# Causal mask as a TensorE matmul in the last head, and even weights for its projection pieces

**Profiler page.** The page is one execution under the profiler, slowest core; times in us unless marked ns, Lnnn a source line. Parts: engine busy times, 40 slices in busy tenths (PEclk is TensorE's granted clock), DMA queues, the critical chain, the costliest instruction groups (busy, mean ns, idle before and its releaser), DMA issues.

```text
span 1758.3 us, 35497 instructions; the slowest of 8 cores (1736.3 to 1758.3 us)
## 1 busy us (share of the span) xinstructions
PE 1664.3 (95%) x11565; PEld 1023.0 (58%) x11752; DVE 744.1 (42%) x1703; ACT 553.2 (31%) x1072; POOL 259.6 (15%) x339
## 2 busy tenths in 40 slices
PE   4799999988999999999999999999999999999995
PEld 1333466665666566656666466665666566665664
DVE  0468744552433343333343334333434343333555
ACT  2355123332232332333232323232323222322333
POOL 2001101120111211120111211111111211111001
PEclk9899999998999999999999999999999999999998
DMA  9994525866765956696766956678655956569546
GB/s 147 171 174 63 61 45 94 119 97 99 109 90 90 137 83 99 95 110 94 118 84 85 137 88 97 94 101 118 97 87 90 138 81 109 86 95 124 89 90 114
DMA packets 443391, 180.25 MB, mean 103 GB/s; under 512 B 316368, under 2 KB 440400, under 8 KB 440656
## 3 DMA queue, kind: packets, MB, share of 16 engines
q0 software_dynamic: 115824, 85.55, 37.6%
q1 hardware_dynamic: 327392, 92.42, 32.3%
HBM read 154.35 MB, written 16.78 MB: 97 GB/s over the span
## 4 chain that ended last, share of the span: by engine, by line
PE 82%; DMA 10%; issue 3%; DVE 2%; ACT 1%; SPq 1%; POOL 0%; another core or an unknown queue 0%; DVEq 0%; ACTq 0%; POOLq 0%
PE pj L560 41%; PE pj L572 24%; PE Ob L737 6%; DMA pp<-pp 6%; PE S L725 5%; DMA ws<-w 2%; PE S L637 2%; PE S L560 2%; DMA ws<-wf 1%; DMA out<-gt 1%; PE Ob L560 1%; SPq L1112 1%; ACT pp L1009 1%; PE pj L578 1%; DVE negm L888 1%
## 5 line engine op out<-in xcount | busy, mean ns | idle before, releaser
L560 PE MATMUL pj<-xn,ws 128*128 128x512 bf16 x3753 | 869.4, 380 | 34.9 <-DMA ws<-w 28.7
L560 PEld LDWEIGHTS pj<-xn,ws 128*128 128x128 bf16 x3872 | 371.6, 98 | 446.9 <-issue 43.0
L1009 ACT ACTIVATE pp<-S,negm 128x1024 bf16<-128x1024 f32 (+2 forms) x378 | 323.6, 859 | 703.6 <-DVE negm L892 377.4
L572 PE MATMUL pj<-ws,xn 128*128 128x256 bf16 x4096 | 482.9, 274 | 12.0 <-DMA ws<-wf 10.8
L572 PEld LDWEIGHTS pj<-ws,xn 128*128 128x128 bf16 x4096 | 398.7, 98 | 78.7 <-issue 14.1
L888 DVE TENSOR_REDUCE negm<-S 128x1 f32<-128x1024 f32 (+2 forms) x378 | 342.6, 908 | 171.7 <-PE S L725 143.9
L1077 POOL DMA_DIRECT2D gt<-xsel x128 | 110.6, 864 | 879.7 <-DVE gt L916 753.5
L916 DVE SCALAR_TENSOR_TENSOR gt<-Ob,rcp,gt 128x128 f32<-128x128 f32 x256 | 89.8, 351 | 270.6 <-PE Ob L737 237.0
L737 PE MATMUL Ob<-vt,pp 128*128 128x128 bf16 x2176 | 166.0, 221 | 26.4 <-DMA pp<-pp 19.4
L737 PEld LDWEIGHTS Ob<-vt,pp 128*128 128x128 bf16 x2176 | 142.2, 98 | 72.3 <-issue 38.7
L898 DVE SCALAR_TENSOR_TENSOR gt<-gt,pj 128x256 f32<-128x256 f32 x128 | 53.9, 421 | 291.5 <-ACT gt L1019 291.2
(11 more groups left out here) (113 smaller groups left out, 470.8 us busy)
## 6 DMA issues: line engine op xcount, KB each, us to landing
ws<-wkqv POOLq DMA_DIRECT2D x112, 256.0 KB, 5.0
xn<-xb POOLq DMA_DIRECT2D x16, 1024.0 KB, 77.3
ws<-wf POOLq DMA_DIRECT2D x64, 256.0 KB, 9.4
gt<-xsel POOLq DMA_DIRECT2D x128, 128.0 KB, 4.4
out<-gt SPq DMA_DIRECT2D x128, 128.0 KB, 2.3
pp<-pp SPq DMA_TRANSPOSE x384, 3.7
ws<-w POOLq DMA_DIRECT2D x4, 1024.0 KB, 35.1
kT<-wkqv POOLq DMA_DIRECT2D x1, 512.0 KB, 123.4
```

What stands on the lines that cost most here:

```text
L560: m = nc.tensor.matmul(dst[:, :], w[:, 128 * ch:128 * ch + 128], xn[:, ts, ch, :], start=(k == 0 and no == 0), stop=(k == 3 and no == 7))
L572: m = nc.tensor.matmul(dst, xn[:, tb // 4, ch, 128 * (tb % 4):128 * (tb % 4) + 128], wfs[:, 256 * ch:256 * ch + 256], start=(ch == 0), sto ...
L1009: nc.scalar.activation(probs(n, k0, k1), scores(n)[:, 0:k1 - k0], AF.Exp, bias=negm[:, top:top + 1], scale=1.0, accum_out=rsum[:, c + h:c ...
```

**Old kernel.**

- time before, median of 3 runs: 1751.46 us (1749.41 to 1758.97)
- the profiled execution's own time: 1759.86 us
- its span, slowest core (core 2): 1758.3 us
- spans of the 8 cores: 1736.3 to 1758.3 us
- TensorE matmul busy (PE): 1664.3 us, 95%
- VectorE busy (DVE): 744.1 us, 42%
- ScalarE busy (ACT): 553.2 us, 31%
- mask add, L886, on VectorE: 256 times, 75.3 us, 294 ns each
- maximum, L888, on VectorE: 378 times, 342.6 us, 908 ns each

**Task.**

```python
xn = layernorm(x)                        # x: (4, 2048, 4096)
q, k, v = xn @ Wq.T + bq, xn @ Wk.T + bk, xn @ Wv.T + bv
scores = einsum('bgkqd,bkld->bgkql', q, k) / sqrt(32)
scores = where(causal, scores, -inf)
s = einsum('bgkql,bkld->bgkqd', softmax(scores), v)
base = xn @ base_W.T
mid  = einsum('bsd,edr->bser', xn, lora_A) * top2_weights   # 8 experts, rank 16
g = silu(base + 2 * einsum('bser,erd->bsd', mid, lora_B))
out = x + s * g
```

**Patch.** In the 32 rows of the last head VectorE no longer adds the mask. Instead TensorE, behind the score matmuls of the part with the diagonal, runs one more matmul into the same accumulation: identity (128x128) times the mask block (128x128). The score matmul ahead of it doesn't close its accumulation. The weights by which the 50 pieces of the last head are laid between its rows become equal; they were 2 for the first 16 rows and 1 for the last 16. The clock model of `build_order` drops the mask's 0.4 us in these rows.

```diff
-LAST_WEIGHT = [2.0] * 16 + [1.0] * 16
+LAST_WEIGHT = [1.0] * 32
+PE_MASK = NSTEP - 32
...
-        vector = max(vector, clock + 0.25) + 0.22 + (k1 - k0) * 0.00104 + 0.4 * (h == len(halves) - 1) + 0.2 * h
+        vector = max(vector, clock + 0.25) + 0.22 + (k1 - k0) * 0.00104 + 0.2 * h + 0.4 * (h == len(halves) - 1 and s < PE_MASK)
...
+                    mask = s >= PE_MASK and k1 == halves_of(s)[-1][2]
                     for k in range(k0, k1, 512):
                         e = min(k1, k + 512)
                         m = nc.tensor.matmul(slot[:, k - k0:e - k0], qT[j][:, 128 * qb:128 * qb + 128],
-                                             kT[i % 2][:, k:e], start=True, stop=True)
+                                             kT[i % 2][:, k:e], start=True, stop=not (mask and e == k1))
+                    if mask:
+                        m = nc.tensor.matmul(slot[:, k1 - k0 - 128:k1 - k0], idb[:, :], maskn[:, :], start=False, stop=True)
                     m.then_inc(sem["s_mm"], 1)
...
-                    if h == both:
+                    if h == both and s < PE_MASK:
                         diag = scores(n)[:, k1 - k0 - 128:k1 - k0]
                         nc.vector.tensor_add(diag, diag, maskn[:, :]).then_inc(sem["masked"], 1)
                         E.wait_ge(sem["masked"], s + 1)
```

**Estimate beforehand.** TensorE was taken to bound the kernel almost everywhere, the last head included. Mask matmuls +2, chain -1 and filled idle time -3 gave about -2 us on 1751.5 us: 1749 us, range 1742 to 1757 us.

**Outcome.** The kernel needs nearly the same time, 0.46% less.

| | before | after |
|---|---|---|
| median of 22 runs | 1755.11 us | 1747.68 us |
| ratio, 95% interval | | 0.9954 (0.9938 to 0.9969) |
| profiled execution's own time | 1759.86 us | 1743.91 us |
| its span, slowest core | 1758.3 us | 1742.3 us |
| spans of the 8 cores | 1736.3 to 1758.3 us | 1730.1 to 1742.3 us |

The kernel became 0.46% faster, about 8 us. The medians are over more runs than the three known before the prediction; a few disturbed executions are left out of the ratio. The forecast was 1749 us.

A forecast was written before the change was run, and what follows sets the result against it.

The forecast's parts named there:

- the likeliest case: Whole kernel: time within 0.5% of before, chance 0.67, against 0.21 for faster by more and 0.12 for slower.
- TensorE bounds the last head, and only behind 1680 us is there room: TensorE busy 117.25 of 120 us up to 1680 us; 10.2 us idle until 1740 us, 14 to 16 in the tail.
- The mask adds 2 us on TensorE: Last head: 32 extra matmuls of 128 columns at 0.07 us, 2.2 us, some 2 us of it where TensorE is full.
- takes 1 us off the chain: VectorE saves 0.4 us a row, about 13 us, but only few rows on the closing chain gain: 0.5 to 1.5 us.
- The weights move 8 pieces in name: Last head: 33 pieces asked ahead of row 16 become 25, nominally 15 us moved back, but few get behind row 16.
- The term of 3 us: Spread of last-head projection pieces fills 2 to 4 us of TensorE's idle time, entered in the sum as -3.
- The strongest way to the other side: Last head: early scores, a Q burst, gate tiles awaiting eviction in one bank; 6 to 8 us more, 1758 us; no separate chance.

**Why the prediction was right, and where it was not.**

The time was right: 1749 us forecast, 1747.7 measured, inside 1742 to 1757, and less than 0.5% faster (0.46%), the likeliest case given. Some of this is luck. The forecast was 2 us less than the 1751.5 us of three runs; over 22 runs the kernel before took 1755.1 us, and the gain was 8 us by the ratio, so a start 3.6 us too low made up for most of a gain forecast too small. The interval of the gain, 0.31 to 0.62%, also reaches over the 0.5%. The account of where the gain comes from was only partly right.

Below, the last head is counted from VectorE's scaling of the last product of the head before to the end of the core, median of the 8 cores: 136.8 us before, 132.0 us after.

**The main cause.** The gain comes from the new place of the work at the end of the list, together with a VectorE that really is as fast as the list supposes. That list needs both the even weights and the clock model without the mask's 0.4 us. At the end of the kernel before, both pieces of the last gate tile stood ahead of the product of row 26. The transposes of rows 28 and 29 wait for that product, since they reuse the buffer places of its probabilities. Behind it TensorE had no projection left, and from row 28 to the end it stood idle 14.5 us, 7.7 us of that waiting for transposes. In the kernel after, three gate pieces (5.7 us) stand behind that product and cover the transposes: 9.7 us idle, and no wait for transposes there in the median of the cores (0.8 us at most). That covering by these pieces is the reason is read from the traces and from the order over eight kernels: with no piece behind row 26's product the wait was 6.7 to 7.7 us, with two 4.2 and 5.7 us, with three 0.0 and 1.7 us. No run moved the pieces alone.

What the runs do show is the share of list and mask. With the new list and the mask left on VectorE the idle time from row 28 on was already 10.7 us, but rows 16 to 23 took 35.9 us against 33.4 with the mask on TensorE, the rows from 28 on 17.3 against 16.1, and the last head gained only 1.6 of its 4.8 us. With the mask on TensorE and the old list it gained nothing (137.2 us against 136.8).

**TensorE bounds the last head, and only behind 1680 us is there room.** Right: 0.7 us idle in the first 16 rows, 22 us behind them.

**The mask adds 2 us on TensorE and takes 1 us off the chain.** The first term was right in size: the next matmul starts 0.05 us after a mask matmul, 1.6 us for 32. The second was mis-sized, since it has no value of its own. On the old list the mask's move took the last head from 136.8 to 137.2 us, net. On either list with even weights it is worth 3.1 to 3.2 us net (135.2 to 132.0, and 147.0 to 143.9 us). On the list of the kernel after, TensorE's idle time falls by 2.7 us with it (19.2 to 16.5), 1.3 us in rows 16 to 23 and 1.0 us from row 28 on, and the clock in rows 16 to 23 is 0.97 and not 0.92; on cores without a clock dip there it is worth 2.6 us (133.9 us on one core, a median of 131.3 on four). The traces show scores waiting for exponents whose place they reuse, and exponents waiting for VectorE.

**The weights move 8 pieces in name, but few get behind row 16, and 2 to 4 us of the idle time fill.** The count was right: 17 pieces stand behind the first score of row 16 in the list, 15 before. The term of 3 us was mis-sized and its place was wrong: 6.3 us of idle time went in the last head, and 4.8 us of it behind row 27, in the tail that the prediction had counted as drained in any case. It had named the wait there, transposed probabilities, as the first of TensorE's waits, without asking what releases the transposes.

**The strongest way to the other side** was that scores run ahead, the Q pieces come as a burst and gate tiles then wait for their eviction, 6 to 8 us more. In the kernel after, such waits of gate pieces from 1680 us on were 2.1 us on the slowest core (1.1 before). A stall of another form is near, and larger: with the weights alone made even, scores of rows 15 to 17 stood together, TensorE waited over 3 us for exponents in front of one of them, and the last head took 147.0 us, 10 us more than before.

**What the prediction left out** is the third edit, the 0.4 us in the clock model: no term of its sum stands for it. It lays a different list. Put back alone it costs 11.9 us (143.9 us instead of 132.0 in the last head of the new kernel); the weights put back alone cost 4.1 us and the mask 3.2.

**A guess of mine that fell.** The trace of before also showed ScalarE standing still 4.9 us for the last gate tile, with the exponents of ready scores queued behind. With these exponents moved ahead of it and nothing else changed, the last head took 136.9 us: the transposes were then issued 0.1 us after the product of row 26, for which they had to wait.

**What stays open.** The last head explains 4.8 us of the 8. Cores reached it 3.4 us earlier (median 1605.0 us, 1608.4 before), where both kernels have the same list. The profiled executions of the other six kernels, with this part unchanged, reached it at 1606.1 to 1608.7 us on one chip and at 1612.8 and 1613.3 us on another, so much of this may be scatter; no run shows it. Also, in all seven changed kernels the whole, by its ratio, lies 0.3 to 3.6 us below what the last head shows against the one profiled execution of before; that execution may have had a shorter last head than most. The time of the slowest of 8 cores gains from less spread, too: the last head took 135.9 to 141.1 us over the cores before and 130.9 to 132.9 after. These shares were not separated. Each last head above is that of one profiled execution.

**What to carry to other kernels.**

In a statically ordered program a constant of the planning model is an edit of the kernel: judge it by the list that it lays, and test it alone, because here the last head changed by +0.4 us with the mask alone (nothing, on cores without a clock dip), by +10.2 us with the weights alone, by -1.6 us with the new list and the old mask, and by -4.8 us with all. At the end of a kernel, ask what releases the last transfers, and try independent matmul work behind that release and not ahead of it: here 5.7 us of it stood there when the idle time of the tail fell from 14.5 to 9.7 us. When an engine visibly stands still in front of the critical work, look for the second condition of that work before moving it.

**What the runs showed of the hardware.**

Several short waits of TensorE can be followed by the lower clock. In the run with the new list and the mask on VectorE, after waits of 1.25, 1.09, 1.28 and 0.41 us of TensorE within 10 us, a gate piece of 16 matmuls took 3.20 us instead of 1.91, at a granted clock of 0.59 of 2.4 GHz, and over rows 16 to 23 of that core the clock was 0.91. What such a dip costs can be read among the cores of the kernel after: the four with a clock of 1.00 in rows 16 to 23 took 32.5 to 32.8 us there and the four with 0.95 took 34.0 to 34.4 us, with the same instructions. That is about 1.5 us, as much as the whole cost of the 32 mask matmuls. Why one core dips and another doesn't was not found: their idle times there are 3.8 to 4.3 and 3.9 to 4.8 us.
